# Two attention layers: the mask added by four quarters of the matmul array, and the row-max parts stored and placed ahead of the loads

## The diff under test

It does two things. In layer 1, for the 12 full key tiles, each of the two mask matmuls (128 rows by 128 columns of the array) becomes two on 64x64 quarters, four in all: two quarters write the first bank from `mbiasT`, two write the second from `mbiasX`, a copy of the mask with its two halves of 64 partitions exchanged, which two transfers on ScalarE's queue make once a batch. Both banks are claimed before the first mask matmul. In both layers, the row-max parts go from `mrow` to DRAM in one transfer and from there to `qx` in two, in place of eight; in the steady batches those of the first half are issued ahead of `load_parts(0)`, and the transpose that makes them moves from step 42 to step 38.

```diff
-AT_T = (35, 36, 37, 38, 39, 40)
-AT_MAX_A = 42
+AT_T = (35, 36, 37, 39, 40, 41)
+AT_MAX_A = 38
...
-        nparts = sb("nparts", [P, QT, 2, HP // 2, 3], BF16)
+        nparts = sb("nparts", [P, QT, 2, 3, HP // 2], BF16)
...
+            mbiasX = sb("mbiasX", [P, 2, KT - 1, S], BF16)
...
-        MAX_IN = 16 * HP
+        MAX_IN = 16 * 2
...
-            def mask_unit(u, bank):
-                t = u // 2 % KT
+            def mask_units(tau, bank_a, bank_b):
+                t = tau % KT
                 w = width(t)
-                nc.tensor.matmul(scores[bank][0:w, :], ident_bf[0:w, 0:w],
-                                 mbiasT[0:w, par, t:t + 1, :].broadcast_to([w, 2, S]), start=True, stop=True)
+                if w < P:
+                    for bank in (bank_a, bank_b):
+                        nc.tensor.matmul(scores[bank][0:w, :], ident_bf[0:w, 0:w],
+                                         mbiasT[0:w, par, t:t + 1, :].broadcast_to([w, 2, S]), start=True, stop=True)
+                    return
+                for at in (0, 64):
+                    rows, across = slice(at, at + 64), slice(64 - at, 128 - at)
+                    nc.tensor.matmul(scores[bank_a][rows, :], ident_bf[rows, rows],
+                                     mbiasT[rows, par, t:t + 1, :].broadcast_to([64, 2, S]), start=True, stop=True)
+                    nc.tensor.matmul(scores[bank_b][across, :], ident_bf[rows, rows],
+                                     mbiasX[rows, par, t:t + 1, :].broadcast_to([64, 2, S]), start=True, stop=True)
...
                     if not first:
-                        mask_unit(2 * tau, bank_a)
+                        if tau == 0:
+                            pe.wait_ge(mbias_crossed, 32)
+                            pe.sem_inc(mbias_crossed, -32)
                         bank_b = slot()
-                        mask_unit(2 * tau + 1, bank_b)
+                        mask_units(tau, bank_a, bank_b)
                     score_unit(2 * tau, bank_a)
...
+                    if b == KT:
+                        act.drain()
+                        act.dma_start(mbiasX[0:64, nxt], mbiasT[64:128, nxt, 0:KT - 1, :]).then_inc(mbias_crossed, 16)
+                        act.dma_start(mbiasX[64:128, nxt], mbiasT[0:64, nxt, 0:KT - 1, :]).then_inc(mbias_crossed, 16)
...
-            def put_maxima(of, half):
+            def stage_maxima(half):
                 sp.wait_ge(mrow_ready, 1)
                 sp.sem_inc(mrow_ready, -1)
+                sp.dma_start(mscr[half], mrow[:, :]).then_inc(max_staged, 16)
+
+            def place_maxima(of, half):
+                sp.wait_ge(max_staged, 16)
+                sp.sem_inc(max_staged, -16)
                 for j in range(2):
-                    for p in range(HP // 2):
-                        r = 3 * (j * (HP // 2) + p)
-                        sp.dma_start(qx[64 * j + MAX_ROW:64 * j + ROWS, of, 4 * half + p, :], mrow[r:r + 3, :])\
-                            .then_inc(max_in, 16)
+                    sp.dma_start(qx[64 * j + MAX_ROW:64 * j + ROWS, of, 4 * half:4 * half + 4, :],
+                                 mscr[half, 3 * j * (HP // 2):3 * (j + 1) * (HP // 2)]
+                                 .rearrange("(s p) q -> s p q", s=3)).then_inc(max_in, 16)
...
             if exp:
-                put_maxima(par, 1)
+                stage_maxima(1)
+                place_maxima(par, 1)
...
                 sp.dma_start(kscr[par].rearrange("s p c k -> (p c) s k"), kparts[:, :, :]).then_inc(staged, 16)
+            if exp and mx_on:
+                stage_maxima(0)
+                place_maxima(nxt, 0)
+            if prep:
                 sp.wait_ge(staged, 32)
...
-            if mx_on:
-                put_maxima(nxt, 0)
+            if mx_on and not exp:
+                stage_maxima(0)
+                place_maxima(nxt, 0)
```

More of the change, by code:

```diff
@@ L194, in attention @@
         parts_in = [[sem(f"parts_in{par}{half}") for half in range(2)] for par in range(2)]
+        max_staged = sem("max_staged")
         max_in = sem("max_in")
@@ L199, in attention @@
         mbias_free = sem("mbias_free")
+        mbias_crossed = sem("mbias_crossed")
         kf_ready = sem("kf_ready")
@@ L214, in attention @@
         mrow_ready = sem("mrow_ready")
-        kscr, qscr, bscr, keepscr = scratch
+        kscr, qscr, bscr, keepscr, mscr = scratch
         PARTS_IN = 16 * (4 * NPROD + (2 if first else 0))
-        MAX_IN = 16 * HP
+        MAX_IN = 16 * 2
         with nc.Block() as block:
@@ L409, in pe_body @@
                         mm = nc.tensor.transpose(scores_bf[bank][0:6 * HP // 2, qt * P:(qt + 1) * P],
-                                                 nparts[:, qt].rearrange("q j p s -> q (j p s)"), ident_bf[:, :])
+                                                 nparts[:, qt].rearrange("q j s p -> q (j s p)"), ident_bf[:, :])
                     mm.then_inc(filled, 1)
@@ L624, in split_maxima @@
                 rest = nm[:, half]
-                nc.gpsimd.tensor_copy(nparts[:, :, :, :, 0], rest)
+                nc.gpsimd.tensor_copy(nparts[:, :, :, 0, :], rest)
                 pool.drain()
-                nc.gpsimd.tensor_tensor(rest, rest, nparts[:, :, :, :, 0], ALU.subtract)
+                nc.gpsimd.tensor_tensor(rest, rest, nparts[:, :, :, 0, :], ALU.subtract)
                 pool.drain()
-                nc.gpsimd.tensor_copy(nparts[:, :, :, :, 1], rest)
+                nc.gpsimd.tensor_copy(nparts[:, :, :, 1, :], rest)
                 pool.drain()
-                nc.gpsimd.tensor_tensor(nparts[:, :, :, :, 2], rest, nparts[:, :, :, :, 1], ALU.subtract)\
+                nc.gpsimd.tensor_tensor(nparts[:, :, :, 2, :], rest, nparts[:, :, :, 1, :], ALU.subtract)\
                     .then_inc(nparts_ready, 1)
@@ L1338, in _ @@
                 nc.vector.tensor_copy(ident_bf[:, :], ident[:, :])
-        scratch = (kscr, qscr, bscr, keepscr)
+        mscr = nc.dram_tensor("max_parts", [2, 3 * HP, S], BF16, kind="Internal").ap()
+        scratch = (kscr, qscr, bscr, keepscr, mscr)
         with ExitStack() as both:
```

## The program it belongs to

```python
x = x + tanh(g_xattn[0]) * L0_xattn(layernorm(x), ctx, ctx, mask_BxS2)     # 16 heads of 8, key mask
x = x + tanh(g_ffn[0])   * L0_ffn(layernorm(x))                            # ternary weights
x = x + tanh(g_xattn[1]) * L1_xattn(ctx, ctx, layernorm(x), mask_BxSxS2)   # 16 heads of 8, full mask
x = x + tanh(g_ffn[1])   * L1_ffn(layernorm(x))                            # 8 experts, top 2

# layer 1's attention
q = (query @ Wq.T).reshape(n, q_len, 16, 8)
scores = einsum('nqhd,nkhd->nhqk', q, k)
scores = where(mask == 0, -1e10, scores)
attn = softmax(scores / sqrt(8), axis=-1)
out = einsum('nhql,nlhd->nqhd', attn, v).reshape(n, q_len, 128)
return out @ Wo.T + bo
```

## Baseline

| what | value |
|---|---|
| device time, median of 3 runs | 4015.37 us (3980.45 to 4030.85) |
| profiled execution | 4011.54 us, span 4009.7 us |
| TensorE matmuls busy | 3552.4 us (89%) |
| VectorE, ScalarE busy | 2370.6 us (59%), 2280.9 us (57%) |
| mask matmuls of layer 1 (L320) | 1664, busy 524.6 us, mean 394 ns |
| idle ahead of L320, of it until the wait at L371 | 62.3 us, 49.4 us |
| transfers `qx<-a_mrow` | 512 of 1.5 KB |

### Profiler output for the unedited kernel

How to read it: one execution, slowest core, us unless ns; L and a number is a source line. 1 busy time by engine, 2 the same in 40 slices (tenths; PEclk the granted TensorE clock), 3 DMA queues, 4 the chain that set the end, 5 groups by cost and what they waited for, 6 DMA issues and landing times. The chain is left out here.

```text
span 4009.7 us, 79058 instructions
## 1 busy us (share of the span) xinstructions
PE 3552.4 (89%) x30112; PEld 1427.1 (36%) x30112; DVE 2370.6 (59%) x4263; ACT 2280.9 (57%) x4426; POOL 752.7 (19%) x675
## 2 busy tenths in 40 slices
PE   1699999988999997825999999999999999997999
PEld 0133333333333332501333333333333333334665
DVE  2577676776667773624565656555666656614555
ACT  0177676776677777601665656566666656672222
POOL 2112122111112110222222212212222222000000
PEclk7599798998889988955998989899999989998999
DMA  4432322333343320045143334333243433101000
GB/s 87 67 56 61 57 58 57 77 66 68 59 68 63 58 43 7 1 78 85 30 69 63 67 51 67 69 53 64 56 67 66 69 62 67 25 2 35 5 5 9
DMA packets 114443, 211.91 MB, mean 53 GB/s; under 512 B 18377, under 2 KB 64889, under 8 KB 114074
## 3 DMA queue, kind: packets, MB, share of 16 engines
q1 hardware_dynamic: 114074, 206.79, 28.8%
HBM read 157.78 MB, written 47.84 MB: 51 GB/s over the span
## 5 line engine op out<-in xcount | busy, mean ns | idle before, releaser
L493 ACT ACTIVATE probs<-a_scores 128x512 f32<-128x512 f32 (+1 forms) x3328 | 1810.2, 596 | 768.5 <-PE a_scores L329 729.7
L594 DVE CUSTOM_DVE_ANT_1 a_masked<-a_rowmax,a_mbias 128x802 bf16<-128x802 f32 x1024 | 1000.1, 993 | 757.1 <-PE a_rowmax L360 746.9
L589 DVE TENSOR_REDUCE a_mx<-a_rowmax 128x1 f32<-128x802 f32 x1024 | 980.9, 989 | 479.3 <-PE a_rowmax L360 472.3
L329 PE MATMUL a_scores<-qx,kx 52*128 52x256 bf16 (+1 forms) x6656 | 1060.4, 285 | 124.8 <-PEq L371 122.0
L360 PE MATMUL a_rowmax<-kx,qx 49*128 49x401 bf16 x4096 | 1035.6, 362 | 123.3 <-PEq L353 95.9
L341 PE MATMUL a_pv<-probs,vx 128*9 128x256 f32 (+1 forms) x13344 | 1093.3, 400 | 8.3 <-issue 7.6
L329 PEld LDWEIGHTS a_scores<-qx,kx 52*128 52x128 bf16 (+1 forms) x6656 | 398.5, 98 | 952.9 <-issue 554.7
L320 PE MATMUL a_scores<-a_mbiasT,ident_bf 128*128 128x512 bf16 (+1 forms) x1664 | 524.6, 394 | 62.3 <-PEq L371 49.4
L360 PEld LDWEIGHTS a_rowmax<-kx,qx 49*128 49x128 bf16 x4096 | 297.7, 98 | 236.1 <-issue 102.8
L341 PEld LDWEIGHTS a_pv<-probs,vx 128*9 128x9 f32 (+1 forms) x13344 | 200.1, 89 | 475.6 <-issue 353.3
L644 POOL TENSOR_SCALAR a_mbias<-a_mask_in 128x1601 bf16<-128x1601 int32 x32 | 180.2, 5631 | 506.1 <-POOLq L642 505.1
(11 more groups left out here) (133 smaller groups left out, 2117.0 us busy)
## 6 DMA issues: line engine op xcount, KB each, us to landing
kx<-key_parts SPq DMA_DIRECT2D x768, 100.1 KB
key_parts<-a_kparts SPq DMA_DIRECT2D x32, 1200.8 KB, 4.6
a_ctxT<-in_ctxT SPq DMA_DIRECT2D x32, 800.5 KB, 18.4
a_mask_in<-in_mask SPq DMA_DIRECT2D x16, 1601.0 KB, 22.3
qx<-query_parts SPq DMA_DIRECT2D x768, 16.0 KB
qx<-a_mrow SPq DMA_DIRECT2D x512, 1.5 KB
a_keep<-key_mask SPq DMA_DIRECT2D x16, 400.2 KB, 16.7
query_parts<-a_qparts SPq DMA_DIRECT2D x32, 192.0 KB, 2.1
```

The costliest lines, as they stand in the source:

```text
L329: mm = nc.tensor.matmul(scores[bank][0:w, pp * S:(pp + 1) * S], kx[at:at + ROWS, par, p, t * P:t * P + w], qx[at:at + ROWS, par, p, :], st ...
L493: nc.scalar.activation(probs[0:w, u % NPB, :], scores[bank][0:w, :], ACT.Exp, scale=SCALE)\
L589: nc.vector.tensor_reduce(mx[:, qt, j, p, half:half + 1], src, AX.XY, ALU.max)\
L594: nc.vector.tensor_tensor_reduce(masked[:, k % 2], src, over, 1.0, LOWEST, ALU.add, ALU.max, mx[:, qt, j, p, half:half + 1]).then_inc(rm_f ...
```

## Forecast, written ahead of the run

The matmul engine was taken to set the pace in layer 1, and waits for row-max parts to cost layer 0 91 us. 4015 - 161 - 70 + 66 = 3850 us, 8 times in 10 between 3780 and 3930.

## Timing with the edit

Change in run time: +3.4%.

The changed kernel took 4166.5 us (median of 4 runs, 4111.71 to 4175.89) against 4016.91 us before: a ratio of 1.034, interval 1.021 to 1.047. It is slower. The ratios compare fast runs alone and so are not quite those of the medians; the run of 4175.89 us is a slow one. Measured once more beside other kernels it took 4121.91 us, ratio 1.027 (1.015 to 1.038). The forecast was 3850 us.

The account below looks back on a forecast made before the run.

Parts of the forecast that it names:

- the loads then begin about 1 us later: Layer 0, SyncE queue: with the row-max parts' transfers issued ahead of them, the 26 loads begin about 1 us later.
- 70 us back in layer 0: Layer 0, a batch's first score matmul: 70 us of its 91 us wait for the row-max parts comes back.
- 20 us lost in layer 1: Layer 1: loads behind the row-max parts and the copy's 0.8 MB beside them cost about 1 us a batch, 20 us.
- The forecast that they work at the same time: Layer 1 mask: four quarters working at once need about 0.21 us, hence 0.21 us less a key step.
- a case without gain: Layer 1 mask: only quarters of one row half overlap, the mask costs what it did; about 3990 us.
- the 161 us for 16 batches: Layer 1 mask: 0.21 us less in 48 of 52 key steps of 16 batches, 768 times, 161 us saved.
- the wait for both banks: Layer 1: both banks must be free before the mask starts, worst where an extra unit takes one; 30 us lost.
- +66 for costs: Layer 1 losses: both banks free 30 us, two ScalarE transfers with a drain 16 us, delayed loads and copy 20 us.

## Looking back

### Why the prediction was wrong

**The main cause: the loads of the next batch but one were put behind a wait.** The prediction said that with the row-max parts ahead of them "the loads then begin about 1 us later", and counted 70 us back in layer 0, where TensorE waited 91.0 us for the parts, and 20 us lost in layer 1. The SyncE queue works in order, and the parts exist only once step 38's transpose has been copied. From storing the key parts to the first load took 4.8 us in layer 0 and now takes 9.9 us; in layer 1 4.7 us became 19.4 us. That the parts would then land early was right: in layer 0, in the six batches with a wait put down to them, they had landed some 12 us before TensorE came to it. But the loads landed close to the end of the batch already there, so the wait only changed its name: 91.0 us for the parts became 113.4 us for the loads, and 35.9 us more come where the loop over pairs of batches turns, for what is not shown. With the order put back and all else of the change kept, the kernel took 3975.6 us, 0.995 of the time before, against 1.034 and 1.027 with it. With the order alone changed in the kernel before, it took 4238.1 us, 1.056. With the row-max parts' placement alone, in three transfers and with the mask as before, it took 4075.5 us, 1.022. The error was to look at when the queue was free in layer 0 and not at when the data that it would now wait for is made, and to price layer 1 by the same 1 us, though its key parts are stored 17 us before the row-max parts can go out.

**A wait costs twice, and the second time was not in the sum.** In the changed kernel the granted clock falls at the start of each of the 14 batches of layer 1; behind such waits eight value matmuls that take 0.62 us took 1.04 us. Over the 14 batches the clock was 0.96 before and 0.90 after. With only the two levels, 1 and 0.5, that is 2 x 0.04 x 1533 = 123 us at half speed before and 2 x 0.10 x 1605 = 321 us after, worth up to half of the 198 us between them, an estimate that is an upper bound since part of it is idle time; layer 1 took 72 us more in all. Before, too, waits of 2.4 to 2.9 us at the loop's turns had that effect, but only in every second batch (in four of them 0.50 to 0.60 over the next 12 us, and 1.00 in the batches between). The prediction priced waits by their length alone.

**The copy of the mask is dear only beside late loads.** It was priced with the loads at 20 us. In the change it runs at the same time as the delayed loads: with the copy left out, layer 1 took 1530 us where the change took 1605 and 1587, and the waiting for the loads fell from 47.3 to 15.4 us. With the loads first, the copy still in, layer 1 took 1487 us. These are single profiles; the ratio of the whole kernel without the copy, 1.017 (1.009 to 1.024), is not clear of that of the change.

**The quarters work as forecast, but their time does not all come back.** The forecast that they work at the same time was right: the four start within 0.01 us of one another, and the step is 1.56 us in place of 1.76. The Trainium skill (TensorEngine Tiling (Array Packing), Restrictions and Gotchas) says that different row tiles cannot access one PSUM bank at once, and in the prediction this was the reason for a case without gain; here quarters of both row halves write one bank together, on different partitions, with no such loss. The mis-sized term is the 161 us for 16 batches, 0.21 us in 48 of 52 key steps; for 14 batches it is 141 us. Measured with the quarters alone, layer 1's 14 batches went from 1533 to 1500 us, and the whole kernel to 0.997 of its time, which is no measurable gain. Counted over the two traces, the saving comes only in key steps with nothing but the four usual matmul groups, some 420 of 728: their median fell from 1.76 to 1.56 us. The other 308 also hold a projection or a transpose, which takes a bank of its own; together they took 731 us before and 738 us with the quarters. By 0.20 us a step that is some 60 us of the 141 that never came, an estimate. In part it is the wait for both banks that the prediction priced at 30 us: the mask waits for ScalarE 30.8 us where it was 12.2. Another part of the shortfall is the clock, 0.93 against 0.96 in that layer: 2 x (0.07 x 1500 - 0.04 x 1533) = 87 us more at half speed, worth up to 44 us. Why the clock falls more often there, and what else holds the 308 steps, was not isolated.

**Where the sum ends.** Forecast: -161 for the quarters, -70 for the placement, +66 for costs. Measured by parts: the quarters alone about -13 us (3982.1 against 3994.7), within the noise, and the placement alone +81 us (4075.5 against 3994.7). The whole change cost 150 us in the first measurement and 92 in the second, so 24 to 81 us are left for the meeting of the two parts, and the lower figure is within the noise. Layer 1 without the copy points to the copy beside late loads as what makes them worse together; it does not prove it. (By its own terms the prediction's case without gain from the quarters is 3850 + 161 = 4011 us, and not the 3990 given.)

### What to carry to other kernels

On a queue that works in order, moving a transfer forward moves everything behind it back to the moment at which that transfer's data exists; before doing so, find when the data is made in each stage and what already waited behind. Where an engine is starved for a few us at the same place in each turn, look at the clock of the stretch behind it as well. Before counting a saving in every step of a loop, sort the steps: here 308 of 728 held one group more, and together they saved nothing.

### What was not expected of the hardware

Four 64x64 quarters of the array, two of them writing one bank from different row halves, took 0.34 us to the next group, where two whole-array matmuls of 512 columns took 0.53. A copy whose two transfers of 384 KB a batch hardly matter with the loads first (7.0 us to landing in the median) went with 57 to 75 us more over 14 batches beside late loads (9.5 us), by single profiles. And the same layer-0 program, in which neither the quarters nor the copy has a part, took 1295 to 1342 us for its 14 batches in four profiles; the gap between the two profiles of the changed kernel, 41 us in that layer, is as large as the effect of the placement there.
